# Four attention layers: a merged value operand, a split first weight load, 64 warm-up matmuls and a new order of work

## The chip, the cores and the metric

One Trainium2 chip, all 8 cores. Each core takes 2 of the 16 batches and all weights; the cores don't exchange anything. The metric is device time in microseconds (us) of the slowest core. TensorE (PE in the profile) does the matmuls, VectorE (DVE), ScalarE (ACT) and GpSimd (POOL) the elementwise work, and SyncE (SP) issues the loads.

## What is computed

Four cross-attention layers in a row, each on the result of the one before. Layers 0 and 3 are wide (16 heads of 64, 1024 inner columns), layers 1 and 2 grouped (16 query heads of 16 that share 4 key and value heads, with an RMS norm ahead). The context is the same for all four. The shapes are 128 query rows by 256 channels, and 128 context rows by 512 channels, for each batch. All values are float32.

```python
# layers 0 and 3
q, k, v = x @ Wq, ctx @ Wk, ctx @ Wv                  # 16 heads of 64
logits = einsum('bhqd,bhkd->bhqk', q, k) * 64 ** -0.5 + col_bias
out = softmax(logits) @ v
x = out @ Wo + bo + x
# layers 1 and 2
xn = x * rsqrt(mean(x * x) + 1e-5) * norm_w
q, k, v = xn @ wq, ctx @ wk, ctx @ wv                 # q 16 heads of 16, k and v 4 heads
out = softmax(einsum('btgrd,bsgd->bgrts', q, k) * 0.25) @ v
x = x + out @ wo
```

## The kernel before

**Arithmetic.** A float32 product is made of three float16 ones: each operand is split in a high part (rounded) and a low part (what is left), and TensorE adds high x high, high x low and low x high in PSUM. Only layer 0's queries are multiplied as float32, straight from the staging buffer (line 489): `Wq` of layer 0 is not split.

**Stages.** All work is cut into stages, named `kind.layer.batch.half` and the like. A stage may have a part on several engines. `round.j` makes the high part of weight piece j (ACT or DVE), `prep.j` its low part (DVE or POOL). `query`, `keys`, `vals`, `small` (keys and values of the grouped layers), `turnx`, `turno` (transposes of the input rows and of the attention result) and `proj` (the output projection) fill one of three PSUM banks (`ring`) on PE; ACT reads the high part out of the bank, DVE the low part, and only then is the bank free for the third next user. `keys1.0.1`, `keys2.0.1`, `keys3.0.1`, `keys.0.1` are four quarters of one such stage, and `vals` and `proj` are cut in the same way.

**One attention step.** For each (layer, batch, half): `score` (PE) makes rough scores, DVE takes their maxima over the keys in a reduction (line 983), `shift` transposes them (line 658) and ACT or DVE copies them out; `expo` (PE, lines 678 and 687) makes the exact scores less the maximum; ACT takes the exponential twice, as float32 and as float16 (`exphi`), and DVE or POOL makes the low part (`expo` on those engines, lines 1007 and 1109). `mix` (PE, line 717) multiplies by the values, of which a column of ones gives the sum. DVE then takes the reciprocal of the sum (line 1017) and multiplies by it (line 1023), which gives `o_rows`. There is one `mix_bank`: the next `mix` waits until DVE has done that. A grouped `mix` has 24 matmuls (2 units of 4 heads, 3 products of high and low) with 17 columns each, and there are 8 such stages, `mix.1.0.0` to `mix.2.1.1`. A wide one has 12 matmuls with 65 columns.

**Loads.** SP issues 31 pieces of at most 512 KB in the order of `PIECES` into 12 staging slots: x (0), Wq of layer 0 (1, 2), the context (3), Wk (4 to 7) and Wv (8 to 11) of layer 0, the grouped keys and values (12, 13), Wo (14, 15), the grouped wq, wo, wq (16 to 18), and layer 3 (19 to 30). From piece 12 on a load waits until its slot has been read.

**Order.** Each engine runs its stages in an order written out by hand in `ORDER`. Nothing is reordered while the kernel runs, so a stage that waits holds up all that stands behind it on its engine. `WARM_UP` is 0: TensorE's first real work is layer 0's queries, in the order 0, 3, 2, 1, and each needs x and its 512 KB piece of `Wq`. POOL's setup begins with a clear of `tokens` and of `ones`.

## Time and profile before

| | us |
|---|---|
| median of 3 runs | 141.61 (140.64 to 142.22) |
| the profiled execution, its time | 140.22 |
| span of its slowest core, from first to last instruction | 138.3 |
| spans of all 8 cores | 136.4 to 138.3 |
| TensorE busy in that span | 122.9 (89%) |
| VectorE, ScalarE, GpSimd busy | 99.6, 81.6, 72.5 |

The time of an execution has 1.9 us around the span. The profiled one was 1.39 us faster than the median. A busy time of TensorE counts each matmul until its modelled end, so that pipelined matmuls overlap and the busy time does not tell their spacing; the spacing is read from the start times in the timeline. All stages of one kind have one line in the profile (line 483 is the three-product matmul of queries, keys and values), and tile names tell them apart.

### The profile page before, as it was taken

What the parts mean: (1) busy time and instruction counts of PE and PEld (TensorE: products, weight loads), DVE (VectorE), ACT (ScalarE), POOL (GpSimd) and SP (SyncE); (2) the same over time, 40 slices, a digit from 0 to 9 for tenths busy, and PEclk for the clock granted to TensorE, in tenths of its full rate; (3) what the DMA queues carried; (4) which work ended last, traced back from release to release, by engine and by line L of the source; (5) the groups of instructions that cost most, each with busy time, mean ns of one, the idle gap of its engine ahead of it and who ended that gap; (6) DMA issues with size and microseconds to landing.
All of it is one profiled execution on the core that took longest, in us unless ns stands there. A gap on an engine that the chain in (4) does not pass through costs nothing.

```text
span 138.3 us, 4193 instructions; the slowest of 8 cores (136.4 to 138.3 us)
## 1 busy us (share of the span) xinstructions
PE 122.9 (89%) x1701; PEld 94.3 (68%) x1710; DVE 99.6 (72%) x203; ACT 81.6 (59%) x158; POOL 72.5 (52%) x71
## 2 busy tenths in 40 slices
...
GB/s 88 227 303 296 308 341 337 328 336 299 346 326 334 302 213 32 5 0 0 5 5 2 0 5 152 0 5 0 2 5 7 0 5 0 5 0 5 0 43 38
DMA packets 5223, 16.27 MB, mean 118 GB/s; under 512 B 722, under 2 KB 980, under 8 KB 5204
## 3 DMA queue, kind: packets, MB, share of 16 engines
...
q8 instruction: 14, 0.23, 0.7%
q14 instruction: 5, 0.04, 0.1%
q10 hardware_dynamic: 12, 0.00, 0.0%
HBM read 15.73 MB, written 0.26 MB: 116 GB/s over the span
## 4 chain that ended last, share of the span: by engine, by line
PE 60%; DMA 19%; DVE 7%; ACT 3%; SPq 3%; issue 3%; POOL 2%; DVEq 0%; POOLq 0%
PE ring L483 26%; DMA staging<-weights 19%; PE ring L736 9%; PE mix_bank L717 8%; PE expo_bank L678 7%; PE ring L726 3%; SPq L459 3%; PE expo_bank L687 2%; DVE shift_in_True L983 2%; POOL expo_lo L1109 2%; PE max_banks L658 2%; PE max_banks L642 1%; PE ring L583 1%; PE max_banks L651 1%; PE max_banks L645 1%
## 5 line engine op out<-in xcount | busy, mean ns | idle before, releaser
L1109 POOL TENSOR_TENSOR expo_lo<-expo,expo_hi 128x512 f16<-128x512 f32 x25 | 29.1, 1175 | 21.5 <-ACT expo_hi L841 14.5
L833 ACT ACTIVATE expo<-expo_bank 128x512 f32<-128x512 f32 x32 | 18.3, 597 | 7.3 <-PE expo_bank L687 7.3
L483 PE MATMUL ring<-ctx_t_hi,w_k_hi 128*128 128x256 f16 x64 | 17.4, 273 | 0.0
L483 PE MATMUL ring<-ctx_t_hi,w_k_lo 128*128 128x256 f16 x64 | 17.4, 273 | 0.0
L483 PE MATMUL ring<-ctx_t_lo,w_k_hi 128*128 128x256 f16 x64 | 17.4, 272 | 0.0
L841 ACT ACTIVATE expo_hi<-expo_bank 128x512 f16<-128x512 f32 x28 | 16.5, 602 | 0.0
L1072 POOL TENSOR_TENSOR w_v_lo<-staging,w_v_hi 128x1024 bf16<-128x1024 f32 x4 | 8.6, 2161 | 8.7 <-ACT w_v_hi L748 7.3
L483 PE MATMUL ring<-w_v_hi,ctx_t_lo 128*128 128x512 f16 x32 | 12.1, 379 | 0.5
L489 PE MATMUL ring<-staging 128*128 128x256 f32 x32 | 9.9, 475 | 3.0 <-DMA staging<-weights 3.0
L983 DVE TENSOR_REDUCE shift_in_True<-max_banks 128x8 f32<-128x1024 f32 x8 | 9.7, 1218 | 3.7 <-PE max_banks L645 3.7
L748 ACT ACTIVATE queries_hi<-ring 128x512 f16<-128x512 f32 x8 | 4.7, 593 | 12.7 <-PE ring L489 9.9
L483 PE MATMUL ring<-w_v_hi,ctx_t_hi 128*128 128x512 f16 x32 | 12.2, 381 | 0.0
L983 DVE TENSOR_REDUCE shift_in_False<-max_banks 128x8 f32<-128x1024 f32 x8 | 9.8, 1224 | 3.3 <-PE max_banks L651 3.3
L1072 POOL TENSOR_TENSOR w_k_lo<-staging,w_k_hi 128x1024 bf16<-128x1024 f32 x5 | 11.3, 2267 | 0.9 <-ACT w_k_hi L748 0.9
L489 PEld LDWEIGHTS ring<-staging 128*128 128x128 f32 x32 | 7.7, 248 | 4.5 <-issue 3.2
L1023 DVE TENSOR_TENSOR o_rows<-mix_bank,inv_sum 128x256 f32<-128x256 f32 (+1 forms) x24 | 9.1, 380 | 1.4
L1017 DVE RECIPROCAL inv_sum<-mix_bank 128x4 f32<-128x4 f32 (+1 forms) x24 | 4.5, 188 | 7.1 <-PE mix_bank L717 7.1
L748 ACT ACTIVATE o_t_hi<-ring 128x256 f16<-128x256 f32 (+1 forms) x14 | 6.6, 476 | 5.1 <-PE ring L726 4.9
L483 PE MATMUL ring<-x_t_hi,w_q_hi 128*128 128x128 f16 x48 | 8.5, 220 | 0.8 <-DVE vals_lo L860 0.8
L736 PE MATMUL ring<-w_o_hi,o_t_hi 128*128 128x256 f16 x32 | 8.8, 273 | 0.2
L736 PE MATMUL ring<-w_o_lo,o_t_hi 128*128 128x256 bf16 x32 | 8.7, 273 | 0.0
L736 PE MATMUL ring<-w_o_hi,o_t_lo 128*128 128x256 f16 x32 | 8.7, 273 | 0.0
(169 smaller groups left out, 386.6 us busy)
## 6 DMA issues: line engine op xcount, KB each, us to landing
...
staging<-weights SPq DMA_DIRECT2D x3, 256.0 KB, 12.0
...
staging<-x_turned SPq DMA_DIRECT2D x1, 256.0 KB, 3.0
x_in<-x_rows SPq DMA_DIRECT2D x1, 256.0 KB, 12.3
bo<-out_bias SPq DMA_DIRECT2D x1, 256.0 KB, 11.9
...
tokens<-token_ids ACTq DMA_DIRECT2D x2, 0.1 KB
```

What stands on the lines that cost most here:

```text
L483: mm = nc.tensor.matmul(dst, lhs(a, c), rhs(b, c), start=c == 0 and a + b == 0, stop=c == chunks - 1 and a == 1)
L489: mm = nc.tensor.matmul(dst, lhs(c), rhs(c), start=c == 0, stop=c == chunks - 1)
L678: nc.tensor.matmul(expo_bank[x][:, cols], lhs, rhs, start=j + k + q == 0, stop=False)
L717: mm = nc.tensor.matmul(mix_bank[:, col:col + dv], probs[:, j * P:(j + 1) * P], rhs, start=j + p + v == 0 and x == xs[0], stop=j == HPU - ...
L736: mm = nc.tensor.matmul(dst[:, 0:C], o_t[b][a][:, c, :], w_o[w][:, c, :] if wide else w_og[w][:, l - 1, c, :], start=c + a + w == 0, stop= ...
L748: return nc.scalar.activation(dst, src, ACT.Copy, scale=scale)
L833: nc.scalar.activation(expo[:, n % P_LANES, :], expo_bank[n % 2][:, :], ACT.Exp).then_inc(exped, 1)
L841: nc.scalar.activation(expo16[0][:, n % P16_LANES, :], expo_bank[n % 2][:, :], ACT.Exp).then_inc(exp_hi["act"], 1)
L983: nc.vector.tensor_reduce(at, max_banks[:, :].rearrange("p (x h k) -> p x h k", x=2, h=HPU), axis=AX.X, op=ALU.max, negate=True).then_inc( ...
L1023: nc.vector.tensor_tensor(dst, src[:, :, 0:dv], inv.broadcast_to([P, heads, dv]), ALU.mult).then_inc(normed, len(xs))
L1072: op = nc.gpsimd.tensor_tensor(lo, src, hi, ALU.subtract)
L1109: nc.gpsimd.tensor_tensor(lo, expo[:, n % P_LANES, :], hi, ALU.subtract).then_inc(split_pool, 1)
```

## The change

Four edits.

1. The grouped values' high part (16 columns), the ones (1) and the low part (16) lie in one operand of 33 columns. A grouped `mix` multiplies the high probabilities by all 33 and the low ones by the first 17, 16 matmuls in place of 24. Its high and low sums stand in separate columns of the bank, and DVE adds them: a copy of 128 columns out of PSUM, an addition, and then the multiplication as before, with two waits of DVE on itself more.
2. The first piece of `Wq` is loaded by two DMAs: the first 256 of its 512 columns in each of two row chunks (256 KB, rows of 1 KB), which is all that `query.0.0` needs, and then the rest.
3. 64 matmuls of 128 x 128 x 128 on a float16 tile of differing numbers run ahead of all else on TensorE. POOL makes the tile in its setup (an index pattern and a conversion, in place of the clear of `ones`).
4. All four orders are new. TensorE has the same 169 stages. The queries go 0, 1, 2, 3, and then the keys 0, 1, 2, 3. Nine parts leave ACT and eight come to it; 14 leave DVE and 16 come; seven `expo` leave POOL and three come, with `prep.10`, `prep.25` and `prep.29`.

```diff
-WARM_UP, WARM_ROWS = (0, 128)
+WARM_UP = 64
 ORDER = {
     "pe": """
-        masks.0 query.0.0 bias.0 query.0.3 query.0.2 query.0.1 keys1.0.1 keys2.0.1 keys3.0.1 keys.0.1 keys1.0.0 keys2.0.0 keys3.0.0
-        keys.0.0 keys1.0.3 keys2.0.3 keys1.0.2 keys3.0.3 keys2.0.2 score.0.0.0 vals1.0.0.0 keys3.0.2 keys.0.3 shift.0.0.0 keys.0.2
...
+        masks.0 query.0.0 query.0.1 query.0.2 query.0.3 bias.0 keys1.0.0 keys2.0.0 keys3.0.0 keys.0.0 keys1.0.1 keys2.0.1 keys3.0.1
+        keys1.0.2 keys.0.1 keys2.0.2 keys1.0.3 keys2.0.3 keys3.0.2 score.0.0.0 keys3.0.3 keys.0.2 keys.0.3 shift.0.0.0 expo.0.0.0
+        vals1.0.0.0 vals1.0.0.1 vals2.0.0.1 score.0.0.1 vals3.0.0.1 vals2.0.0.0 vals3.0.0.0 shift.0.0.1 expo.0.0.1 vals.0.0.1
+        vals.0.0.0 vals1.0.1.0 vals2.0.1.0 vals3.0.1.0 score.0.1.0 vals1.0.1.1 vals2.0.1.1 mix.0.0.0.0 vals3.0.1.1 vals.0.1.1
+        shift.0.1.0 mix.0.0.0.1 vals.0.1.0 expo.0.1.0 turno.0.0.0 mix.0.0.1.0 score.0.1.1 small.1 shift.0.1.1 mix.0.0.1.1 small.2
...
-        shift.1.1.1 expo.1.1.1 proj.1.0 mix.1.1.0 keys1.3.3 keys2.3.3 keys3.3.3 mix.1.1.1 keys.3.3 turno.1.1.0 vals1.3.0.1
...
+        vals.3.1.0 expo.1.1.1 proj.1.0 mix.1.1.0 keys1.3.3 keys2.3.3 keys3.3.3 mix.1.1.1 keys.3.3 turno.1.1.0 turnx.2.0 proj.1.1
...
     "act": """
...
-        round.12 round.13 keys.0.3 keys.0.2 round.14 expo.0.0.0.0 expo.0.0.0.1 exphi.0.0.0.1 exphi.0.0.0.0 vals.0.1.0 round.17
-        shift.0.0.1 expo.0.0.1.0 expo.0.0.1.1 exphi.0.0.1.0 vals.0.0.0 exphi.0.0.1.1 shift.0.1.0 vals.0.1.1 expo.0.1.0.0
...
+        query.0.0 query.0.1 round.4 query.0.2 round.6 query.0.3 round.7 keys.0.0 bias.0 round.8 keys.0.1 round.10 round.11 keys.0.2
+        keys.0.3 expo.0.0.0.0 round.12 expo.0.0.0.1 round.14 round.15 shift.0.0.1 round.16 expo.0.0.1.0 vals.0.0.0 round.17
+        expo.0.0.1.1 vals.0.0.1 round.18 exphi.0.0.1.1 round.20 exphi.0.0.1.0 vals.0.1.0 expo.0.1.0.0 round.19 vals.0.1.1 turno.0.0.0
...
     "dve": """
-        extras.c extras.0 extras.q extras.3 round.3 query.0.0 query.0.3 round.5 prep.5 prep.4 query.0.2 query.0.1 prep.7 prep.8
...
-        mix.0.0.0.1 score.0.1.1 mix.0.0.1.0 small.1 mix.0.0.1.1 turno.0.0.0 mix.0.1.0.0 turno.0.0.1 small.2 mix.0.1.0.1 proj.0.0
-        expo.0.1.1.1 mix.0.1.1.0 front.1.0 mix.0.1.1.1 turno.0.1.0 turnx.1.0 turno.0.1.1 query.1.0 score.1.0.0 proj.0.1 prep.25
...
+        extras.c extras.0 extras.3 round.3 query.0.0 query.0.1 extras.q prep.4 round.5 prep.5 query.0.2 query.0.3 keys.0.0 prep.7
+        prep.8 keys.0.1 round.9 prep.9 score.0.0.0 shift.0.0.0 keys.0.2 keys.0.3 exphi.0.0.0.0 score.0.0.1 exphi.0.0.0.1 prep.14
...
+        mix.0.1.0.0 turno.0.0.1 small.2 expo.0.1.1.0 mix.0.1.0.1 proj.0.0 mix.0.1.1.0 front.1.0 mix.0.1.1.1 turno.0.1.0 turnx.1.0
...
     "pool": """
-        prep.3 ones.0 ones.1 ones.3 prep.6 prep.11 prep.12 prep.13 expo.0.0.0.1 prep.17 expo.0.0.0.0 expo.0.1.0.0 prep.23 prep.21
...
+        ones.0 ones.1 ones.3 prep.3 prep.6 prep.10 prep.11 prep.12 prep.17 prep.13 expo.0.0.1.0 prep.21 prep.20 expo.0.1.0.0
...
-                sp.dma_start(staged(j), src).then_inc(slot_loaded[slot(j)], 16)
+                if j == FIRST_WQ:
+                    dst, src = (t.rearrange("p (c n) -> p c n", c=XC) for t in (staged(j), src))
+                    sp.dma_start(dst[:, :, 0:2 * P], src[:, :, 0:2 * P]).then_inc(first_units_loaded, 16)
+                    sp.dma_start(dst[:, :, 2 * P:], src[:, :, 2 * P:]).then_inc(slot_loaded[slot(j)], 16)
+                else:
+                    sp.dma_start(staged(j), src).then_inc(slot_loaded[slot(j)], 16)
...
-            pe.wait_ge(pool_ready, ONES_READY)
+            pe.wait_ge(pool_ready, HEAT_READY)
             for _ in range(WARM_UP):
-                nc.tensor.matmul(mix_bank[:, 0:P], ones[0:WARM_ROWS, :], ones[0:WARM_ROWS, :], start=True, stop=True)
+                nc.tensor.matmul(mix_bank[:, 0:P], heat[:, :], heat[:, :], start=True, stop=True)
...
+                        if s[2] == 0:
+                            wait_landed(piece("x", 0))
+                            pe.wait_ge(first_units_loaded, 16)
+                        else:
+                            wait_landed(piece("x", 0), piece("q", 0, s[2] // 2))
...
+
+                        for x in xs:
+                            k = UNIT[(l, b, h, x)]
+                            rhs = vals_g[:, b, l - 1, 2 * h + x, :]
+                            pe.wait_ge(*exp_hi_by((l, b, h, x)))
+                            for p, wide_rhs in enumerate((rhs, rhs[:, 0:HD_GROUP + 1])):
+                                if p == 1:
+                                    pe.wait_ge(*split_of(("expo", l, b, h, x)))
+                                for j in range(HPU):
+                                    col = (x * HPU + j) * (2 * HD_GROUP + 1)
+                                    mm = nc.tensor.matmul(mix_bank[:, col:col + (2 - p) * HD_GROUP + 1], expo16[p][:, k % P16_LANES, j * P:(j + 1) * P], wide_rhs,
+                                                          start=j + p + x == 0, stop=j == HPU - 1 and p + x == 2)
+                    for x in xs if wide else ():
...
                     nc.vector.reciprocal(inv, src[:, :, dv:dv + 1]).then_inc(inverted, len(xs))
+                    if not wide:
+
+                        nc.vector.tensor_copy(low_g[:, 0:heads, :], src[:, :, dv + 1:2 * dv + 1]).then_inc(lowered, 1)
+                        dve.wait_ge(lowered, GROUP_MIXES.index(s[1:]) + 1)
+                        nc.vector.tensor_tensor(both_g[:, 0:heads, :], src[:, :, 0:dv], low_g[:, 0:heads, :], ALU.add).then_inc(added, 1)
+                        dve.wait_ge(added, GROUP_MIXES.index(s[1:]) + 1)
                     dve.wait_ge(inverted, n + len(xs))
                     if wide:
...
-                    nc.vector.tensor_tensor(dst, src[:, :, 0:dv], inv.broadcast_to([P, heads, dv]), ALU.mult).then_inc(normed, len(xs))
+                    nc.vector.tensor_tensor(dst, src[:, :, 0:dv] if wide else both_g[:, 0:heads, :], inv.broadcast_to([P, heads, dv]), ALU.mult).then_inc(normed, len(xs))
...
-            ready(nc.gpsimd.memset(ones[:, :], 1.0))
+            ready(nc.gpsimd.iota(heat_i[:, :], pattern=[[37, P]], base=0, channel_multiplier=19))
+            ready(nc.gpsimd.tensor_copy(heat[:, :], heat_i[:, :]))
```

## Rows read from the trace of the kernel before

**Rows 1.** The page's head.

```profile
span 138.3 us, 4193 instructions; the slowest of 8 cores (136.4 to 138.3 us)
```

**Rows 2.** Windows: stretch, its us, each engine's busy us (instructions), PEclk, DMA share, GB/s.

```profile
0.00:7.35 7.35, 0.23 (x1) 0.20 (x2) 4.09 (x17) 1.28 (x1) 2.70 (x15) 1.00 0.69 165
7.35:12.39 5.04, 5.04 (x12) 3.96 (x13) 4.59 (x13) 0.60 (x1) 0.15 (x1) 1.00 1.01 306
12.39:17.14 4.75, 4.75 (x23) 3.97 (x21) 2.95 (x5) 2.56 (x4) 3.76 (x7) 1.00 0.96 299
...
20.00:40.00 20.00, 18.73 (x197) 12.47 (x198) 15.07 (x17) 13.62 (x24) 9.71 (x8) 1.00 0.99 326
...
60.00:110.00 50.00, 48.32 (x749) 36.19 (x753) 36.01 (x74) 32.08 (x68) 28.76 (x22) 1.00 0.04 13
```

**Rows 3.** Waits of TensorE: us in total, times, longest us.

```profile
PE expo_bank L687 <- ACT shift L748: 1.1, 1, 1.1
...
PE ring L726 <- DVE o_rows L1023: 0.9, 3, 0.5
PE mix_bank L717 <- issue: 0.9, 1, 0.9
PE ring L483 <- DVE vals_lo L860: 0.8, 1, 0.8
```

**Rows 4.** Timeline of the opening: start us, us, engine, line, operation [idle before <- releaser].

```profile
0.74 0.38 SPq L459 DMA_DIRECT2D staging<-x_turned  x1
...
2.88 0.24 POOL L1058 IOTA col_i<- 128x128 int32 x1
...
3.17 16.09 SPq L459 DMA_DIRECT2D staging<-weights  x12
...
7.35 3.75 PE L489 MATMUL ring<-staging 128*128 128x256 f32 x8 [2.95 <-DMA staging<-weights]
...
11.39 0.69 DVE L873 CAST ctx_t_hi<-staging 128x1024 f16<-128x1024 f32 x1 [0.17 <-DMA staging<-ctx_turned]
...
14.31 1.05 ACT L748 ACTIVATE w_k_hi<-staging 128x1024 f16<-128x1024 f32 x1
...
15.77 1.22 DVE L880 TENSOR_TENSOR w_k_lo<-staging,w_k_hi 128x1024 bf16<-128x1024 f32 x1
...
17.14 0.27 PE L483 MATMUL ring<-ctx_t_hi,w_k_hi 128*128 128x256 f16 x1
```

**Rows 5.** From issue to landing: the page's x, and piece 4, issued at 3.17.

```profile
staging<-x_turned SPq DMA_DIRECT2D x1, 256.0 KB, 3.0
...
DMA to landing us min/median/max: 9.7/9.7/9.7
```

**Rows 6.** Timeline of TensorE around the grouped mix at 69.44 us.

```profile
69.44 0.26 PE L717 MATMUL mix_bank<-vals_g_hi,expo_hi 128*128 128x17 f16 x4
...
70.06 0.22 PE L483 MATMUL ring<-x_t_hi,w_q_hi 128*128 128x128 f16 x1
...
70.72 0.27 PE L483 MATMUL ring<-ctx_t_hi,w_k_hi 128*128 128x256 f16 x1
```

**Rows 7.** Timeline of VectorE behind the grouped mix that ended near 99.7 us.

```profile
99.75 0.20 DVE L1017 RECIPROCAL inv_sum<-mix_bank 128x8 f32<-128x8 f32 x1
100.06 0.29 DVE L1023 TENSOR_TENSOR o_rows<-mix_bank,inv_sum 128x128 f32<-128x128 f32 x1
```

**Rows 8.** Timeline, all engines, at the waits of TensorE in layers 0 and 1.

```profile
36.19 1.06 ACT L748 ACTIVATE w_og_hi<-staging 128x1024 f16<-128x1024 f32 x1 [1.38 <-DMA staging<-weights]
...
57.03 0.68 DVE L1007 TENSOR_TENSOR expo_lo<-expo,expo_hi 128x512 f16<-128x512 f32 x1
...
58.37 0.28 PE L717 MATMUL mix_bank<-vals_hi,expo_hi 128*128 128x65 f16 x4 [0.88 <-issue]
...
84.82 0.41 PE L726 MATMUL ring<-ident,o_rows 128*128 128x128 f32 x2 [0.18 <-DVE o_rows L1023]
```

**Rows 9.** One step of the chain that ended last: start us, us, what.

```profile
41.33 0.78 PE expo_bank L678 x24
```

More of the change, by code:

```diff
@@ L83 @@
[L83 to L86 removed]
+        vals1.3.1.0 keys3.3.2 mix.1.0.1 shift.1.1.0 expo.1.1.0 score.1.1.1 keys.3.2 vals2.3.1.0 vals3.3.1.0 shift.1.1.1 turno.1.0.0
@@ new lines @@
+        keys1.3.1 keys2.3.1 keys3.3.1 mix.2.1.1 keys.3.1 query.3.0.0 turno.2.1.0 query.3.0.1 score.3.0.0 proj.2.1 shift.3.0.0
+        turnx.3.1 expo.3.0.0 score.3.0.1 query.3.1.0 shift.3.0.1 expo.3.0.1 mix.3.0.0.0 score.3.1.0 query.3.1.1 mix.3.0.0.1
+        shift.3.1.0 expo.3.1.0 mix.3.0.1.0 score.3.1.1 turno.3.0.0 mix.3.0.1.1 shift.3.1.1 expo.3.1.1 mix.3.1.0.0 turno.3.0.2
+        proj0.3.0 mix.3.1.0.1 turno.3.0.3 proj1.3.0 mix.3.1.1.0 turno.3.1.0 proj2.3.0 proj.3.0 mix.3.1.1.1 proj0.3.1 turno.3.1.2
@@ L87 @@
+        turno.3.1.3 proj1.3.1 proj2.3.1 proj.3.1
     """,
     "act": """
-        query.0.0 query.0.3 round.4 round.6 query.0.2 round.7 query.0.1 round.8 keys.0.1 keys.0.0 round.10 round.9 bias.0 round.11
-        round.12 round.13 keys.0.3 keys.0.2 round.14 expo.0.0.0.0 expo.0.0.0.1 exphi.0.0.0.1 exphi.0.0.0.0 vals.0.1.0 round.17
-        shift.0.0.1 expo.0.0.1.0 expo.0.0.1.1 exphi.0.0.1.0 vals.0.0.0 exphi.0.0.1.1 shift.0.1.0 vals.0.1.1 expo.0.1.0.0
-        exphi.0.1.0.0 expo.0.1.0.1 round.21 round.23 vals.0.0.1 exphi.0.1.0.1 small.1 turno.0.0.0 shift.0.1.1 small.2 expo.0.1.1.0
@@ L110 @@
-        score.1.0.1 front.1.1 expo.1.0.0.0 shift.1.0.1 turnx.1.1 keys.3.0 query.1.1 expo.1.0.1.0 score.1.1.0 mix.1.0.0 round.26
-        score.1.1.1 exphi.1.1.0.0 mix.1.0.1 keys.3.2 shift.1.1.1 turno.1.0.0 vals.3.1.0 proj.1.0 prep.18 mix.1.1.0 expo.1.1.1.1
-        mix.1.1.1 front.2.0 keys.3.3 prep.29 turno.1.1.0 turnx.2.0 vals.3.0.1 proj.1.1 query.2.0 front.2.1 score.2.0.1 turnx.2.1
-        shift.2.0.1 vals.3.0.0 score.2.0.0 exphi.2.0.1.0 query.2.1 score.2.1.0 exphi.2.0.0.0 shift.2.1.0 mix.2.0.1 score.2.1.1
@@ new lines @@
+        turno.0.1.1 query.1.0 score.1.0.0 proj.0.1 score.1.0.1 front.1.1 expo.1.0.0.0 shift.1.0.1 turnx.1.1 keys.3.0 mix.1.0.0
+        query.1.1 expo.1.0.1.1 score.1.1.0 mix.1.0.1 score.1.1.1 keys.3.2 exphi.1.1.0.0 turno.1.0.0 shift.1.1.1 vals.3.1.0 proj.1.0
+        expo.1.1.1.0 mix.1.1.0 expo.1.1.1.1 front.2.0 mix.1.1.1 keys.3.3 turno.1.1.0 turnx.2.0 proj.1.1 query.2.0 front.2.1
+        score.2.0.1 shift.2.0.1 turnx.2.1 vals.3.0.0 score.2.0.0 exphi.2.0.1.0 query.2.1 shift.2.0.0 score.2.1.0 mix.2.0.1
```

111 lines of the change are left out of this document (53 added, 58 removed).

## The prediction

> **What bounds the kernel now.** I read four views in this order. The windows show TensorE nearly always busy once it runs: 48.3 of 50 us in the grouped layers [rows 2]. So a microsecond counts if it comes off TensorE's own work or off a wait of TensorE. The list of its waits gives the second kind: 1.1, 0.9, 0.9 and 0.8 us after the opening, and no more above 0.5 by name except at layer 3's end [rows 3]. The timeline of the opening gives the rest: TensorE has nothing to do until `Wq`'s first piece lands at 7.35 us, works on layer 0's queries until about 16.9, and starts the keys at 17.14 [rows 4]. The opening is the largest item. Its queries run slowly at first: 12 matmul records in the 5.04 us from 7.35 on, and 23 in the next 4.75 [rows 2]. That is 0.42 us a record (256 columns in two passes, 1.2 GHz) and then 0.21 (2.4 GHz), though the granted clock reads 1.00 in both: that column tells nothing of this step, the spacing does. TensorE had been idle before, but for one tiny transpose.
>
> **Edits 2 and 3, the opening.** POOL's index pattern costs 0.24 us [rows 4]; the conversion isn't in the trace, and I take 0.3, the kind of the pattern itself (bounds 0 and 1.0). With POOL's setup beginning near 0.9 the tile is ready at about 1.6 us. At the low level 128 columns take 0.107 us, at the high one 0.056: twelve such matmuls filled 0.66 us [rows 6]. If the clock rises 5.04 us after the first matmul, as here, 47 warm-ups are done by 6.64 and the other 17 take 0.95, so the warm-up ends at 7.6. Bounds: all at the high level 5.2, all at the low one 8.45. The half piece of `Wq` is no limit: x landed at 0.74 + 3.0 = 3.74 [rows 4, 5] and the whole 512 KB at 7.35, so half of it should be there by 5.5.
>
> From 7.6 the queries run at the high level: 8 records of 0.216 are 1.73 us a unit, so units 0 to 2 end at 12.8. Unit 3 needs unit 0's bank; VectorE holds `round.3` ahead of it, which waits for the context at 11.39 [rows 4], so the bank is free at 12.75 and unit 3 ends at 14.5, `bias.0` at 14.8. `keys.0.0` also needs piece 4: it lands at 3.17 + 9.7 = 12.87 [rows 4, 5], ACT rounds it in 1.05, VectorE finishes unit 1 and `extras.q` (0.7) by then, and `prep.4` takes 1.22 [rows 4]: ready at 15.4. So the keys start at 15.5 in place of 17.14: **-1.6 us**. After that the landings are ahead of the four key units. Bounds: 15.3 if nothing but landing, rounding and splitting counts (-1.8), and +1.1 in a rival below. The extra issue and rows of 1 KB where there were 4 KB could delay all landings; the 16 DMA engines are busy at a share of about 1 anyway [rows 2], so only the size of the rows counts, for 512 KB, and I allow 0.5 us.
>
> **Edit 1, the grouped mixes.** TensorE spends 70.06 - 69.44 = 0.62 us on 24 matmuls [rows 6], 26 ns each for 17 columns, which at 2.4 GHz would be 7 ns: something other than columns sets this. 33 columns would be 14 ns and stay under it, so a matmul less saves 26 ns and a wider one costs nothing (bound: 7 ns more on half of them, 0.4 us in all). 8 stages less 8 matmuls: 64 x 26 = **-1.6 us**. VectorE pays for it. Now it takes 0.60 us from the reciprocal to the end of `o_rows` [rows 7]. To this come a copy and an addition of 128 columns, each near the 0.29 of the multiplication, and one more wait on itself, 0.11 (from the reciprocal's end at 99.95 to 100.06): 0.69 us a stage, 5.5 in all. VectorE's load in layers 1 and 2 goes from 36.0 of 50 us [rows 2] to 40.6. Behind the addition on its engine stand `score`, `keys`, `vals` and `proj` parts; TensorE waits on it at the next `mix` (its bank) and at `turno`. I read the new TensorE order for what lies between. `mix.1.1.0` to `mix.1.1.1` has three quarters of a key unit (18 matmuls of 0.11, 2.0 us), `mix.2.0.1` to `mix.2.0.0` about 1.7, `mix.2.1.0` to `mix.2.1.1` 2.2, and the first `turno` of a pair has 3 or 1.6: all cover 1.3 us. Only `mix.1.1.1` to `turno.1.1.0` has one quarter, 0.66 us. TensorE already waits there, 0.18 us at 84.82 [rows 8], so the whole 0.69 is added: **+0.7 us**. If the cover fails everywhere it is 5.5.
>
> **Edit 4, the order.** Three waits have a cause that the order states. At 37.4 TensorE had stood 1.1 us [rows 3] for `shift.0.0.1`, which ACT ran only behind `round.17`, and that behind the landing of the grouped wo at 36.17 [rows 8]. The new order has this shift ahead of `round.16` and `round.17`. What is late next is `expo.0.0.1.1`, which feeds `expo.0.1.0` and `mix`, with some eight quarters of values between: **-1.1 us**. At 58.37 TensorE had stood 0.88 for the bank, because VectorE made `expo.0.1.1.1`'s low part (0.68) ahead of `mix.0.1.1.0` [rows 8]. That part is POOL's now: I take **-0.6**, since about 0.3 of latency stays. The 0.8 at `query.2.0` (for the bank of `vals.3.0.1`) goes, but `proj.1.1` and `query.2.0` now stand right behind `turno.1.1.0` and `turnx.2.0`, whose results they need. I take 0, with 0.8 both ways. The remaining moves shift some 2 us of work between engines, none of which is full, and I can find no wait that they must cause.
>
> **Sum.** -1.6 - 1.6 + 0.7 - 1.1 - 0.6 = -4.2. Against the profiled execution, 138.3 of span [rows 1] and 140.22 of time, that is 136.0. The median of before is 1.39 above that execution, which gives 137.4. A hand-written order on shorter stages will leave some new small waits; each of the old ones was 0.2 to 1.1, so I add 0.4: **137.8 us**, 2.7% faster.
>
> **Rivals.**
>
> *The landings set layer 0 (10%).* In the new order ACT rounds piece 20 ahead of `exphi.0.0.1.0`, and `expo.0.1.0` on TensorE waits for that. Pieces 18 to 20 are 1.3 MB behind the landing at 36.17; at 326 GB/s [rows 2] they are in at 40.2, and with 1.05 and 0.6 on ACT the stage is free at 41.9. TensorE gets there at 15.5 + (41.33 - 17.14 - 1.1) [rows 9] + 3.3 (the values and mixes now ahead of it) = 41.9. It is on the edge. For it: the weights are on the chain to 36 us. Against it: only a landing 2.7 us late would eat what the start and the shift gain. Then 140.5, no change.
>
> *VectorE's longer step is on the path (9%).* If the orders are so tight that all 5.5 us count and not 0.7, the time is 137.8 + 4.8 = 142.6, still within 1% of before. For it: three waits on `o_rows` now [rows 3]. Against it: the work between, above.
>
> *The warm-up doesn't warm (4%).* If the clock rises only after 5 us of queries, the queries start at 8.45 in place of 7.35 and end as much later: +1.1 in place of -1.6, 140.5, no change. For it: nothing; the engine's records don't tell a warm-up from a query.
>
> *The granted clock falls (7%).* This is the one that ends slower. Eight cores now start dense matmuls on differing numbers at once. If the grant falls, every us of TensorE-bound time from 17 to 120 is stretched, 1.0 us for each percent; it decides from a mean of 0.95, where it costs 5.4 and gives 143.2. I price it at 0.93: 145.5. Against it: the same eight cores run dense matmuls for 100 us now and the grant reads 1.00 in each window [rows 2]. The Trainium skill, page "TensorE: Matmul & The Clock Gate", Part 1, speaks against this change: it says that a peak-current limit takes a die to 13/16 of the clock soon after a third core starts dense matmuls, and that it depends on the data, so that all-ones operands would not trip it. By that rule the whole TensorE-bound stretch would be some 23% longer, before and after alike; the trace of before does not agree with it.
>
> **How the numbers follow.** The forecast has 70%, its own range 135.5 to 140.0: the landing, the conversion and the two-sided 0.8 give 1.8 each way, and small waits the rest. The three middle rivals (23%) end at 140.5 to 142.6. The range is 135.4 to 141.8, which leaves out the last of VectorE's case and the clock's, and some of the forecast's tails. Faster by over 1% (under 140.2) 0.70, within 1% (about what a measurement of this kernel can tell) 0.23, slower 0.07.
>
> **What would show it.** The warm-up: 64 matmuls from 1.6 us, whose spacing falls from 0.107 to 0.056 before their end, queries 0.21 apart from the first record, and first keys at 15.5. The mixes: 16 matmuls in 0.42 us, and 1.29 us from VectorE's reciprocal to the end of `o_rows`. The order: no wait of TensorE over 0.5 us near 37 and 58, and 0.9 before `turno.1.1.0`. `expo.0.1.0` starts near 42 with all four value stages done. I am wrong if keys start after 16.5, if waits on `o_rows` sum to over 3 us, or if the new order's own waits in layer 0 pass 2 us.

## The result and the profile after

| | before | changed |
|---|---|---|
| median, same chip | 141.12 us (140.37 to 142.22, 4 executions) | 145.9 us (144.93 to 148.85, 4 executions) |
| ratio | | 1.0311, 95% interval 1.0253 to 1.0369: slower |
| profiled execution, its time | 140.22 us | 148.85 us |
| spans of the 8 cores | 136.4 to 138.3 us | 140.8 to 147.0 us |
| granted clock, mean of a core | 0.998 to 1.000 | 0.965 to 0.988 |

The forecast was 137.8 us and its range ended at 141.8. The profiled execution of the changed kernel had one core, 5, that lost 3 us to a late context in the opening and no other did, so core 0 (141.5 us) is read here. A ratio, here and below, is to the kernel before on the same chip, and leaves out executions in which the cores of one die took longer at a lower granted clock, or that took over 1.5% more than the fastest of their kernel; a median has all of them, so the two can differ.

The list of TensorE's waits on core 0, from 10 us on: us in total, times, longest.

```profile
PE ring L751 <- DVE o_rows L1055: 3.2, 1, 3.2
PE mix_bank L742 <- issue: 1.7, 2, 1.4
PE max_banks L675 <- DVE shift_in_True L1008: 0.9, 2, 0.6
PE ring L496 <- DVE w_k_lo L905: 0.9, 1, 0.9
PE ring L761 <- DVE o_t_lo L885: 0.8, 1, 0.8
PE mix_bank L731 <- POOL expo_lo L1144: 0.5, 1, 0.5
```

Against [rows 3] one line stands out. The first transpose of layer 1's second batch, `turno.1.1.0` (line 751), waits 3.2 us, where [rows 8] had 0.18. It does so on all eight cores. Three timelines of core 0 show why: TensorE's, VectorE's and GpSimd's.

```profile
84.32 0.27 PE L496 MATMUL ring<-ctx_t_hi,w_k_lo 128*128 128x256 f16 x1
87.81 0.41 PE L751 MATMUL ring<-ident,o_rows 128*128 128x128 f32 x2 [3.22 <-DVE o_rows L1055]
```

```profile
82.47 0.29 DVE L1055 TENSOR_TENSOR o_rows<-both_g,inv_sum 128x128 f32<-128x128 f32 x1
...
83.28 2.25 DVE L977 TENSOR_SCALAR x_norm<-x_res,inv_rms 128x256 f32<-128x256 f32 x1
85.46 0.19 DVE L1043 RECIPROCAL inv_sum<-mix_bank 128x8 f32<-128x8 f32 x1
85.58 0.23 DVE L1046 COPY low_g<-mix_bank 128x128 f32<-128x128 f32 x1
85.84 0.29 DVE L1048 TENSOR_TENSOR both_g<-mix_bank,low_g 128x128 f32<-128x128 f32 x1
86.22 1.44 DVE L1055 TENSOR_TENSOR o_rows<-both_g,inv_sum 128x128 f32<-128x128 f32 x1
```

```profile
83.27 2.12 POOL L1105 TENSOR_TENSOR w_v_lo<-staging,w_v_hi 128x1024 bf16<-128x1024 f32 x1 [0.88 <-ACT w_v_hi L773]
85.35 2.17 POOL L1105 TENSOR_TENSOR w_o_lo<-staging,w_o_hi 128x1024 bf16<-128x1024 f32 x1
```

The same multiplication took 0.29 us at 82.47 and 1.44 at 86.22. The normalisation (line 977) took 2.25 us where the kernel before, on its core 0, had 0.34:

```profile
84.19 0.34 DVE L952 TENSOR_SCALAR x_norm<-x_res,inv_rms 128x256 f32<-128x256 f32 x1
```

Each of the two long ones ends 0.14 us behind a GpSimd subtraction (83.27 + 2.12 = 85.39, then 85.53; 85.35 + 2.17 = 87.52, then 87.66). Between the two, three operations that read PSUM took their usual time beside the second subtraction. So VectorE's operations whose operands all lie in SBUF seem to stand until GpSimd's running operation is done. The new order put `prep.26` and `prep.29` right behind `rms.2.0` on GpSimd, beside exactly these two.

Windows of core 0 (as [rows 2]) show what the idle time brought with it. The granted clock falls to half behind a wait: after the 1.4 us at 54.8 to 56.2, and again after the 3.2 us. The last line is core 1.

```profile
54.00:58.00 4.00, 2.28 (x35) 1.65 (x33) 3.31 (x7) 2.17 (x5) 1.56 (x3) 1.00 0.28 111
58.00:61.00 3.00, 2.84 (x13) 2.04 (x14) 2.25 (x6) 2.05 (x5) 3.00 (x2) 0.50 0.00 0
...
84.32:87.66 3.34, 0.27 (x3) 0.00 (x0) 3.21 (x6) 0.60 (x1) 3.19 (x2) 1.00 0.00 0
88.00:92.00 4.00, 3.19 (x23) 2.52 (x22) 1.73 (x5) 1.41 (x5) 0.23 (x1) 0.59 0.00 0
```

```profile
88.00:95.00 7.00, 5.71 (x28) 3.60 (x28) 3.30 (x8) 1.90 (x6) 0.95 (x2) 0.51 0.00 0
```

0.59 over 4 us is 4 x 0.41 = 1.6 us of full speed lost on core 0, on top of the wait, and 7 x 0.49 = 3.4 us on core 1. The fall behind 56 us came on core 0 alone; the second on all eight.

The 1.4 us wait has the same neighbour: VectorE's `expo.0.1.1.0` takes 1.66 us instead of 0.68, beside GpSimd's operation of the same kind. That one ends at 54.96, and VectorE's at 55.50, so nearly all of VectorE's own 0.68 came behind it. In the opening a cast of two columns takes 1.02 us and holds up `prep.4`. VectorE's two lines, then GpSimd's two:

```profile
13.70 1.02 DVE L913 CAST bias_hi<-bias_cols 128x2 f16<-128x2 f32 x1
...
53.84 1.66 DVE L1032 TENSOR_TENSOR expo_lo<-expo,expo_hi 128x512 f16<-128x512 f32 x1
```

```profile
12.56 2.13 POOL L1105 TENSOR_TENSOR ctx_t_lo<-staging,ctx_t_hi 128x1024 f16<-128x1024 f32 x1 [6.48 <-DVE ctx_t_hi L898]
...
53.80 1.16 POOL L1144 TENSOR_TENSOR expo_lo<-expo,expo_hi 128x512 f16<-128x512 f32 x1 [0.51 <-ACT expo_hi L866]
```

The warm-up itself went as forecast. TensorE in the opening, core 0 (compare [rows 4]):

```profile
1.56 6.22 PE L535 MATMUL mix_bank<-heat 128*128 128x128 f16 x64 [1.56 <-POOL heat L1084]
...
7.92 7.14 PE L502 MATMUL ring<-staging 128*128 128x256 f32 x32
...
16.27 0.27 PE L496 MATMUL ring<-ctx_t_hi,w_k_hi 128*128 128x256 f16 x1 [0.89 <-DVE w_k_lo L905]
```

### The profile page after: what moved, and what is told of

Read it like the earlier page. It is cut to its first block, busy times and chain, and to the rows that moved or that the text cites. A ratio compares the mean times of both kernels' runs of the same rounds, so it can differ in the third digit from the quotient of the medians.

```text
span 147.0 us, 4217 instructions; the slowest of 8 cores (140.8 to 147.0 us)
## 1 busy us (share of the span) xinstructions
PE 129.7 (88%) x1710; PEld 99.3 (68%) x1710; DVE 109.9 (75%) x220; ACT 82.8 (56%) x158; POOL 74.9 (51%) x70
## 2 busy tenths in 40 slices
DMA packets 5623, 16.27 MB, mean 111 GB/s; under 512 B 738, under 2 KB 1508, under 8 KB 5604
## 4 chain that ended last, share of the span: by engine, by line
PE 64%; DVE 18%; DMA 7%; issue 5%; ACT 2%; SPq 1%; POOL 0%; DVEq 0%; ACTq 0%; POOLq 0%
PE ring L496 30%; PE ring L761 9%; PE expo_bank L695 8%; DMA staging<-ctx_turned 7%; PE mix_bank L742 4%; PE ring L751 3%; DVE w_k_lo L905 3%; DVE shift_in_True L1008 2%; PE expo_bank L704 2%; DVE w_v_lo L905 2%; DVE o_rows L1055 2%; PE max_banks L675 2%; PE mix_bank L731 2%; PE max_banks L659 1%; DVE queries_lo L885 1%
## 5 line engine op out<-in xcount | busy, mean ns | idle before, releaser
L1144 POOL TENSOR_TENSOR expo_lo<-expo,expo_hi 128x512 f16<-128x512 f32 x21 | 24.5, 1177 | 27.4 <-ACT expo_hi L866 19.6
L1105 POOL TENSOR_TENSOR w_v_lo<-staging,w_v_hi 128x1024 bf16<-128x1024 f32 x6 | 13.9, 2318 | 7.7 <-ACT w_v_hi L773 7.7
L496 PE MATMUL ring<-w_v_lo,ctx_t_hi 128*128 128x512 bf16 x32 | 12.4, 388 | 0.0
L1105 POOL TENSOR_TENSOR w_k_lo<-staging,w_k_hi 128x1024 bf16<-128x1024 f32 x5 | 10.7, 2142 | 3.1 <-ACT w_k_hi L773 2.0
L502 PE MATMUL ring<-staging 128*128 128x256 f32 x32 | 8.8, 434 | 2.9 <-DVE queries_lo L885 2.9
L751 PE MATMUL ring<-ident,o_rows 128*128 128x128 f32 x40 | 7.1, 288 | 3.6 <-DVE o_rows L1055 3.6
L773 ACT ACTIVATE keys_hi<-ring 128x512 f16<-128x512 f32 x8 | 4.8, 599 | 9.1 <-PE ring L496 9.1
L502 PEld LDWEIGHTS ring<-staging 128*128 128x128 f32 x32 | 6.6, 212 | 4.3 <-DVE queries_lo L885 3.3
L885 DVE SCALAR_TENSOR_TENSOR o_t_lo<-ring,o_t_hi 128x256 f16<-128x256 f32 (+1 forms) x14 | 7.3, 532 | 2.6 <-ACT o_t_hi L773 2.5
L773 ACT ACTIVATE w_k_hi<-staging 128x1024 f16<-128x1024 f32 x6 | 6.4, 1062 | 5.1 <-DMA staging<-weights 5.1
```

The source lines that it names most:

```text
L496: mm = nc.tensor.matmul(dst, lhs(a, c), rhs(b, c), start=c == 0 and a + b == 0, stop=c == chunks - 1 and a == 1)
L502: mm = nc.tensor.matmul(dst, lhs(c), rhs(c), start=c == 0, stop=c == chunks - 1)
L751: mm = nc.tensor.transpose(dst[:, (c - first) * P:(c - first + 1) * P], o_rows[:, b, c * P:(c + 1) * P], ident[:, :])
L773: return nc.scalar.activation(dst, src, ACT.Copy, scale=scale)
L885: return nc.vector.scalar_tensor_tensor(out=dst, in0=src, scalar=scale, in1=hi, op0=ALU.mult, op1=ALU.subtract)
L1105: op = nc.gpsimd.tensor_tensor(lo, src, hi, ALU.subtract)
```

## The experiments

Theory A: VectorE's operations on SBUF operands stand behind GpSimd's. Theory B: VectorE's step, longer by edit 1, is itself the loss. The first four expectations call them theory 1 and theory 2, and theory 3 is that the warm-up disturbs the clock. Theories C and D are on the fall of the clock to 0.81 that the later runs showed.

**Moving the two subtractions.** The changed kernel, GpSimd's order altered.

```diff
-rms.2.0 prep.26 prep.29 rms.2.1
+rms.2.0 rms.2.1 prep.26 prep.29
```

> The changed kernel with one move in GpSimd's order: the low parts of pieces 26 and 29 stand behind rms.2.1 in place of ahead of it, so GpSimd is idle while VectorE makes x_norm and o_rows of layer 1's second batch. Theory 1 (these two VectorE operations, whose operands all lie in SBUF, cannot run while GpSimd's long subtraction does: 2.25 and 1.44 us in place of 0.35 and 0.29): both are back at 0.35 and 0.29, TensorE's wait of 3.2 us before turno.1.1.0 falls to 0.9 or less, its clock no longer drops behind it (3.4 us at half speed, 1.7 lost), so 3.5 to 4.5 us less: 141.4 to 142.4. Theory 2 (VectorE's longer normalisation as such is what costs): nothing changes beyond 0.5 us. Theory 3 (the warm-up disturbs the clock): the mean granted clock stays at 0.976 on most cores and the time within 0.5 us.

Measured: 142.63 us, ratio 1.0131 (1.0045 to 1.0218). The normalisation takes 0.35 us and the multiplication 0.29, the waits on `o_rows` sum to 1.0 us in two, and the clock is back at 0.988 to 1.0. Moving two instructions gives back more than half of the loss, by the ratios 1.8 of 3.1%; the median is 0.2 us above the forecast. One of the 4 executions, at 154.23 us, had two cores at a mean clock of 0.84, of which more below. They now hold the next normalisation, and TensorE waits 0.9 us for that one. VectorE, then GpSimd, core 0:

```profile
83.98 0.35 DVE L977 TENSOR_SCALAR x_norm<-x_res,inv_rms 128x256 f32<-128x256 f32 x1
...
85.50 0.29 DVE L1055 TENSOR_TENSOR o_rows<-both_g,inv_sum 128x128 f32<-128x128 f32 x1
...
89.86 2.21 DVE L977 TENSOR_SCALAR x_norm<-x_res,inv_rms 128x256 f32<-128x256 f32 x1
```

```profile
89.80 2.12 POOL L1105 TENSOR_TENSOR w_v_lo<-staging,w_v_hi 128x1024 bf16<-128x1024 f32 x1
```

**The sum in PSUM.** The changed kernel with `both_g` in spare columns of the mix bank, so that the multiplication has one operand in PSUM again.

```diff
+both_g = mix_bank[:, 3 * P:4 * P].rearrange("p (h d) -> p h d", h=2 * HPU)
```

> The changed kernel, but the sum of the high and low halves is written to a free part of the mix bank in PSUM, so that the last multiplication reads PSUM and not SBUF alone. GpSimd's order is untouched. Theory 1: o_rows takes 0.29 us in place of 1.44 while GpSimd is busy, x_norm still 2.25; TensorE's wait falls from 3.2 to about 2.0 us, and the clock perhaps no longer drops: 1.2 to 2.9 us less. Theory 2: the chain of four operations is as long as before, nothing changes (under 0.3 us).

Measured: 144.72 us, ratio 1.0311 (1.0213 to 1.0409). The multiplication takes 0.29 us and the longest wait is 2.1 us instead of 3.2; the normalisation still takes 2.25. So 1.1 us of the wait was the multiplication's. By the ratio nothing was gained, though by the medians 1.2 us: the intervals are too wide to tell.

**No warm-up, and no merged operand.** `WARM_UP = 0` in the changed kernel; and edits 2 to 4 without edit 1.

> The changed kernel without its 64 warm-up matmuls. Theory 3 (they disturb the clock, or take a share of a power budget): faster than the changed kernel, by 1 us or more, and the granted clock back at 1.00. Theory 1: the two later drops of the clock stay, and the opening is slower (queries at half speed from 6 us on, keys about 1 us later): 0.5 to 1.5 us slower than the changed kernel.

> The changed kernel (split load, warm-up, new order) with the grouped mix of before: two operands, 24 matmuls, one multiplication out of PSUM. Theory 1: o_rows is back at 0.29 us, x_norm of layer 1 still 2.25; TensorE's wait before turno.1.1.0 falls from 3.2 to about 1.4 us (1.15 of blocked and 0.69 of added work gone); TensorE does 1.6 us more. 0.5 to 2 us faster than the changed kernel, more if the clock no longer drops. Theory 2 (the longer step costs wherever it stands): 4 us or more faster. If the order alone is at fault: no change beyond 1 us.

Measured: 145.87 us, ratio 1.0358 (1.0256 to 1.0459) without the warm-up, with the same clock of 0.974 to 0.988: it neither causes the loss nor gains anything that can be measured. So theory 3 falls. Without edit 1, 141.81 us, ratio 1.0006 (0.9952 to 1.006). In 2 of its 10 executions, at 155 us, two or four cores had a mean clock of 0.84; the other eight took 139.84 to 143.46 us, 1.005 of the kernel before in the median.

By the time alone this is theory B's forecast (4 us or more faster), and it is not what theory A said either. A expected the normalisation at 2.25 us still and a wait of 1.4 before `turno.1.1.0`. The normalisation took 0.34 or 0.35 us on all eight cores, and core 0 waited 0.18 us. VectorE, then GpSimd, core 0 of the run without edit 1:

```profile
82.19 0.34 DVE L964 TENSOR_SCALAR x_norm<-x_res,inv_rms 128x256 f32<-128x256 f32 x1
```

```profile
82.50 2.13 POOL L1085 TENSOR_TENSOR w_v_lo<-staging,w_v_hi 128x1024 bf16<-128x1024 f32 x1 [0.88 <-ACT w_v_hi L760]
```

Here the normalisation starts 0.31 us ahead of GpSimd's subtraction and escapes it. In the changed kernel it starts 0.01 us behind it (83.28 and 83.27) and is held for 1.9. So edit 1 has a part in both holds: it takes the multiplication's PSUM operand away, and with its longer step VectorE comes to the normalisation 0.3 us later against the subtraction. The order makes the meeting possible; without edit 1 it doesn't come about.

**Each edit on the kernel before.** Edit 1 alone, edit 4 alone, edits 2 and 3, and edits 1 to 3.

> The kernel before with the merged operand alone (edit 1), its orders, loads and warm-up unchanged. Theory A (VectorE operations whose operands all lie in SBUF stand still while GpSimd works): the multiplication is now such an operation, and the price is due only where GpSimd is at work beside it. The grouped stage loses 64 matmuls of 26 ns, 1.6 us, and pays about 0.7 at the first transpose of layer 1's second batch, and up to 1 more where a GpSimd subtraction or a low part of exponentials of 1.2 to 2.1 us runs: 139.5 to 141.5 us against 140.7. Theory B (the longer VectorE step itself is the loss, 0.69 us on each of 8 stages): 143 to 145 us, with a wait of over 2 us before that transpose though the order is the old one.

> The kernel before with the four new orders alone (edit 4). Theory A: the normalisation of layer 2's rows is still held for about 2 us by GpSimd's low part of the grouped value weights, since that comes from the order, but the attention result is made from PSUM and not held: the wait before the first transpose of layer 1's second batch is 1.3 us and not 3.5, and the opening is the old one, so 142 to 143.5 us against 140.7. Theory B (the order costs nothing by itself, only the longer step does): 140 to 141 us.

> The kernel before with the split first load and the 64 warm-up matmuls alone (edits 2 and 3), old order. Its second query unit needs the last third of the query weights, so the queries start 0.3 to 1.8 us earlier at most and run at 0.21 us a matmul from the first. If the start of the keys sets the rest (my forecast): 139.4 to 140.2 us. If the landings or the rounding and splitting of the weights behind set layer 0: keys start up to 1 us earlier and the time is 140.3 to 141 us, no change.

> Edits 1, 2 and 3 with the old order: the changed kernel with edit 4 undone. Theory A (the new order puts GpSimd's long subtractions beside VectorE's short steps): most of the loss is gone, no wait of over 2 us before the first transpose of layer 1's second batch, granted clock 0.99 or more, 139 to 141.5 us. Theory B (the longer step is the loss): 143 to 145 us. If the granted clock falls through the matmuls themselves, it falls here too.

Edit 1 alone: 146.16 us, ratio 1.0361 (1.0319 to 1.0403). That is above theory B's 143 to 145 even, and my theory A's 139.5 to 141.5 missed. But the trace has A in it: on core 4 the wait on `o_rows` is longest where four low parts follow each other on GpSimd. VectorE, GpSimd and TensorE:

```profile
103.40 1.17 DVE L1041 TENSOR_TENSOR o_rows<-both_g,inv_sum 128x128 f32<-128x128 f32 x1
```

```profile
99.89 4.54 POOL L1129 TENSOR_TENSOR expo_lo<-expo,expo_hi 128x512 f16<-128x512 f32 x4 [0.76 <-DVE expo_hi L1011]
```

```profile
104.72 0.41 PE L737 MATMUL ring<-ident,o_rows 128*128 128x128 f32 x2 [1.54 <-DVE o_rows L1041]
```

99.89 + 4.54 = 104.43, and the multiplication ends at 104.57. Waits on `o_rows` sum to 3.5 us from 60 to 112 us there, and on five of the eight cores the clock was at half for some us (0.974 to 0.988 in the mean).

Edit 4 alone: 142.98 us, ratio 1.0132 (1.0097 to 1.0167). The time lies where A put it, but by luck: the normalisation that A had held took 0.35 us, and no wait on `o_rows` passed 0.4. What TensorE waited for more than in the kernel before lies elsewhere: 1.4 us before a wide `mix` on cores 0, 1, 3 and 4, 1.0 before a projection on all eight, and more in the opening on the two slowest cores. That edits 2 to 4 together cost nothing that can be measured and edit 4 alone 1.3% was measured on two chips; what edits 2 and 3 give back there is not settled. Edits 2 and 3 together: 155.08 us, a miss for both forecasts. In each of 5 executions two to six cores fell to a mean clock of about 0.84, and the other cores, whose spans are 137.2 to 142.5 us, show no gain. Edits 1 to 3: 158.87 us with the same fall in 3 of 4, and 149.8 us in the fourth, so that the old order doesn't save the change; both theories' forecasts, 139 to 141.5 and 143 to 145, missed.

**The hold by itself.** In one execution, behind the whole work of the kernel before, seven VectorE operations with GpSimd idle, then the same seven beside back-to-back GpSimd subtractions. The operations appended are no part of the kernel.

```diff
+for op in probes():
+    link(nc.vector.tensor_copy(dve_gap[:, 0:P], mix_bank[:, 0:P]))
+    link(op())
...
+for k, op in enumerate(probes()):
+    dve.wait_ge(probe_pool, k + 1)
+    link(nc.vector.tensor_copy(dve_gap[:, 0:P], mix_bank[:, 0:P]))
+    link(op())
...
+for k in range(8):
+    nc.gpsimd.tensor_tensor(staging[3 + k][:, :], pool_in[:, :], pool_in[:, :], ALU.subtract).then_inc(probe_pool, 1)
```

> The kernel before with a measurement appended: after all its work VectorE does seven short operations on all-SBUF or PSUM operands with GpSimd idle, and then the same seven, each begun while GpSimd runs one of eight back-to-back subtractions of 1024 columns from SBUF to SBUF (2.1 us each in the kernel). The appended work adds some 25 us to the end and is no part of the kernel. Theory A: the multiplication of two SBUF operands, the scaling of an SBUF operand (the form of the layer norm) and the rounding of an SBUF operand to float16 take up to 2 us beside GpSimd where they take 0.2 to 0.35 alone, since they last until the subtraction ends; the copy from PSUM, the addition of PSUM and SBUF, and the three-operand form from PSUM take 0.2 to 0.3 both times. Theory B (VectorE was held by something else in the kernel, such as its own queue or a semaphore): all seven take the same time in both rounds. For the reduction of one SBUF operand I have no forecast.

VectorE on core 0, the operations under test. The first four lines have GpSimd idle, the others have it at work:

```profile
135.92 0.29 DVE L1048 TENSOR_TENSOR staging<-staging 128x128 f32<-128x128 f32 x1
...
137.22 0.35 DVE L1050 TENSOR_SCALAR staging<-staging,minus_half 128x256 f32<-128x256 f32 x1
...
137.94 0.23 DVE L1051 CAST x_t_hi<-staging 128x128 f16<-128x128 f32 x1
...
139.83 0.29 DVE L1054 TENSOR_REDUCE staging<-staging 128x1 f32<-128x128 f32 x1
...
141.88 1.76 DVE L1048 TENSOR_TENSOR staging<-staging 128x128 f32<-128x128 f32 x1
...
144.00 0.29 DVE L1049 TENSOR_TENSOR staging<-mix_bank,staging 128x128 f32<-128x128 f32 x1
...
145.82 1.57 DVE L1050 TENSOR_SCALAR staging<-staging,minus_half 128x256 f32<-128x256 f32 x1
...
147.75 1.47 DVE L1051 CAST x_t_hi<-staging 128x128 f16<-128x128 f32 x1
...
149.58 0.29 DVE L1052 COPY staging<-mix_bank 128x128 f32<-128x128 f32 x1
...
151.42 0.29 DVE L1053 SCALAR_TENSOR_TENSOR x_t_hi<-mix_bank,staging 128x128 f16<-128x128 f32 x1
...
153.27 0.29 DVE L1054 TENSOR_REDUCE staging<-staging 128x1 f32<-128x128 f32 x1
```

```profile
141.60 14.95 POOL L1141 TENSOR_TENSOR staging<-staging 128x1024 f32<-128x1024 f32 x8
```

GpSimd's eight take 14.95 / 8 = 1.87 us each, so the first ends at 143.47, and the multiplication of two SBUF operands at 141.88 + 1.76 = 143.64. It, the scaling and the cast are held to the end of the running subtraction. The three with a PSUM operand are not, nor is the reduction of one SBUF operand. That VectorE is held in this way is shown, in the forms forecast.

**Does the tile's content matter?** Edits 2 and 3 with a tile of ones, and each of the two edits alone.

```diff
-ready(nc.gpsimd.iota(heat_i[:, :], pattern=[[37, P]], base=0, channel_multiplier=19))
-ready(nc.gpsimd.tensor_copy(heat[:, :], heat_i[:, :]))
+ready(nc.gpsimd.memset(heat_i[:, :], 1))
+ready(nc.gpsimd.memset(heat[:, :], 1.0))
```

> The kernel before with edits 2 and 3, as in the run that undid edits 1 and 4, but the warm-up tile is filled with ones in place of differing numbers. In that run the granted clock read 0.81 from the middle of the keys on, on two to six cores, in each of five executions. Theory C (64 matmuls on differing numbers, begun on all eight cores at the same instant, draw the current that lowers the grant): with equal numbers the grant is 1.00 on all cores and the time is 140 to 141 us. Theory D (it is the earlier start of dense work on all cores, whatever the numbers): 0.81 again on some cores in most executions, 153 to 156 us.

> The kernel before with the 64 warm-up matmuls alone (edit 3). Theory D1: the granted clock reads 0.81 on some cores in most executions, 153 to 156 us. Theory D2: 1.00 everywhere. If the keys start as early as the landing of piece 4 or 5 allows and this set the rest, 139.5 to 140.2 us; if the landings set it, 140.5 to 141.2 us, no change. If neither edit alone brings the 0.81, it takes both.

> The kernel before with the split first load alone (edit 2). With edits 2 and 3 together the granted clock read 0.81 from 21 us on, on two to six cores, in every execution, whether the warm-up tile held differing numbers or ones. Theory D1 (the warm-up brings it): here the grant is 1.00 everywhere and the time is 140 to 141.3 us, since the start of the keys hardly moves. Theory D2 (the earlier start of the real queries brings it): 0.81 on some cores in most executions, 153 to 156 us.

Ones: 155.26 us, all 6 executions with cores at 0.84 in the mean, so theory C falls. The warm-up alone had them in 6 of 10, the split load alone in 4 of 10; neither D1 nor D2 is right alone, and the more of the two the more often. In some 70 executions of the kernel before, run beside these, there was none. In the executions without the fall, the warm-up is worth a ratio of 0.9999 (0.9962 to 1.0035) and the split load 1.0041 (0.999 to 1.0091). Windows of the warm-up alone, core 2, which ended at 151.9 us:

```profile
21.00:23.00 2.00, 2.00 (x19) 1.71 (x18) 2.00 (x3) 1.00 (x2) 0.00 (x0) 0.88 1.01 348
23.00:40.00 17.00, 16.74 (x159) 10.00 (x161) 10.46 (x12) 11.18 (x20) 9.23 (x7) 0.81 1.00 340
60.00:110.00 50.00, 47.69 (x629) 34.19 (x632) 33.59 (x68) 28.74 (x62) 22.25 (x17) 0.81 0.05 12
```

The clock goes to 0.81 at 22 us and stays. In this execution cores 2 to 5 fell and cores 0, 1, 6 and 7 did not; which cores it takes changes from one execution to the next. In all 28 executions that have this fall, with whatever edits, it took cores by pairs: 0 and 1, 2 and 3, 4 and 5, 6 and 7. What starts it is not settled.

**Repairing the change.** All four edits, the sum in PSUM, and GpSimd's two subtractions each held until VectorE has normalised; then the same without the warm-up.

```diff
+YIELD_TO = {26: ("front", 2, 0), 29: ("front", 2, 1)}
...
-rms.2.0 prep.26 prep.29 rms.2.1
+rms.2.0 prep.26 rms.2.1 prep.29
...
+if j in YIELD_TO:
+    pool.wait_ge(dve_fronted, count("dve", ("front",), YIELD_TO[j]))
```

> The changed kernel, all four edits, with the sum of the high and low columns written to spare columns of the mix bank, and GpSimd's subtractions of weights 26 and 29 each held back until VectorE has normalised the rows of the batch ahead of it. Theory A: both normalisations take 0.35 us, no result of attention in the grouped layers is held by these two, TensorE's wait before the first transpose of layer 1's second batch is about 0.9 us, no grouped wait comes in place of it, the granted clock doesn't fall there, and the time is 140.5 to 142 us against 145.9: what is left above the kernel before is layer 0's. Theory B (the longer step): 143 us or more.

> The repaired changed kernel (sum in the mix bank, GpSimd's two subtractions held back) without the 64 warm-up matmuls. With them one execution in four had two cores at a granted clock of 0.84. Theory D1: no execution has a core under 0.97 for more than the few us behind a wait, and the median is 141 to 142.5 us, as with the warm-up in its undisturbed executions. If the warm-up is worth what I forecast, 1.6 us less the later landings' share, it is 143 us or more.

Measured: 142.32 us in the median of 4, just above A's range: three at 140.28 to 142.68 and one at 152.73 with two cores at 0.84. Without the warm-up 140.84 us in 10 executions, none with such cores: ratio 1.0014 (0.9977 to 1.0051). Both normalisations take 0.35 us and the longest wait on `o_rows` is 0.7. So without the holds nothing measurable is left of the 3.1%. The waits of layer 0 remain, 1.7 us at `mix.0.1.1.x` and 0.9 at the keys; the grouped layers pay for them: from the first grouped `mix` to the last, core 0 takes 37.7 us against 39.7 in the kernel before.

**A version from both.** The old orders up to layer 1's first query, the new ones behind it with the same two holds, without edits 1 to 3; then with edit 1 and its sum in PSUM.

> None of edits 1 to 3. The old orders up to layer 1's first query, the new orders behind it, with weight 18's subtraction put in behind layer 1's scores, and GpSimd's subtractions of weights 26 and 29 held back behind VectorE's normalisations. If the new order's loss lies in layer 0 and in the held normalisation, the grouped stage is 44 to 45 us where it was 46.2 and all else is as before: 138.5 to 140 us against 140.9. If the old layer 0 and the new rest don't fit (weights rounded or subtracted too late), 141 us or more.

> The spliced orders (old up to layer 1's first query, new behind it, the two subtractions held back), with edit 1 and its sum in the mix bank, without edits 2 and 3. Theory A: TensorE saves 64 matmuls of 26 ns, 1.6 us, in the grouped layers, and gives back 0.7 to 1.2 at the first transposes of layer 1's second batch, since nothing of the sum is held by GpSimd: 139 to 140.2 us, 0.3 to 1.2 under the spliced kernel's 140.2. Theory B (VectorE's longer step costs more than TensorE gains even where nothing holds it): 141 us or more.

Measured: 140.25 us, ratio 0.9961 (0.9924 to 0.9998), and with edit 1 139.82 us, ratio 0.9921 (0.9879 to 0.9964). That is the fastest of all, 0.8% ahead of the kernel before, and inside its forecast; the first missed its own by 0.25 us. With edit 1, waits on `o_rows` sum to 1.2 us. The merged operand costs nothing here; the gain of 0.4% between the two is not clear of their intervals.

**Edit 1 without the hold, in the old order.**

> The kernel before with edit 1 alone and its sum in spare columns of the mix bank, old orders. Edit 1 alone cost 5.3 us, with waits before three transposes of grouped layers of up to 1.9 us start to start, two of them behind a multiplication held by GpSimd (0.75 and 1.17 us where 0.29 is its own time). Theory A: the multiplication takes 0.29 us everywhere, these two waits are 0.4 and 0.9 shorter, the granted clock doesn't fall behind them, and the time is 141 to 143 us. Theory B (the loss in the old order is VectorE's longer step alone): 144.5 us or more, as with the sum in SBUF.

Measured: 143.85 us, ratio 1.0168 (1.013 to 1.0207), above A's 143 and below B's 144.5. The multiplication is 0.29 us in all eight stages on core 0. From 60 to 112 us its waits on `o_rows` sum to 2.2 us, against 0.4 in the kernel before, and it waits 1.3 us for the mix bank, against none. So of the 3.6% that edit 1 costs in the old order, 1.9 are the hold and the clock behind it. The other 1.7 are the longer step, net of what TensorE saves. Both theories have a part in the old order.

## Why the prediction was wrong

**Edit 1, VectorE's side (+0.7 forecast).** This step failed: that only the added 0.69 us would be paid, at one transpose. I named the place rightly, `turno.1.1.0`, and the step's own length: reciprocal to `o_rows` is 81.71 to 82.76 where nothing holds it, 1.05 us against 1.29 forecast. But I took the multiplication's 0.29 us over from PSUM to SBUF, and never asked what ran on GpSimd at that moment, nor what the later VectorE would now run beside. The wait was 3.2 us in place of 0.9. Of it, 1.1 goes when the multiplication reads PSUM, and 2.5 when neither operation meets a subtraction; the clock at half cost 1.6 more on core 0 and over 3 on core 1. The sign of edit 1 as a whole was wrong, 4.3 us slower in the new order (1.0311 less 1.0006, of 141) where I had 0.9 faster.

The Trainium skill has the rule. Its page "SBUF — State Buffer", section "SBUF: two separate sides", says that VectorE and GpSimd share a pair of ports under an exclusive lock, taken for a whole instruction by whichever is first, and that it concerns VectorE operations in a two-port mode or with two SBUF inputs. The probe agrees in each of its seven operations. The kernel before shows it too: on its core 0 two subtractions on VectorE took 1.72 us at 80.42, beside a GpSimd operation, and 0.76 at 41.80, with GpSimd idle since 40.17.

```profile
80.42 1.72 DVE L880 TENSOR_TENSOR w_q_lo<-staging,w_q_hi 128x256 bf16<-128x256 f32 x2
```

```profile
80.55 1.31 POOL L1109 TENSOR_TENSOR expo_lo<-expo,expo_hi 128x512 f16<-128x512 f32 x1 [1.09 <-ACT expo_hi L841]
```

**Edit 1, TensorE's side (-1.6).** Right. Timeline of TensorE on core 0, as [rows 6]:

```profile
69.64 0.27 PE L731 MATMUL mix_bank<-vals_g,expo_hi 128*128 128x33 f16 x4
69.76 0.24 PE L731 MATMUL mix_bank<-vals_g,expo_lo 128*128 128x17 f16 x4
69.86 0.25 PE L731 MATMUL mix_bank<-vals_g,expo_hi 128*128 128x33 f16 x4
```

Four take 0.10 to 0.12 us whatever their 33 or 17 columns, 16 about 0.43.

**Edits 2 and 3 (-1.6).** The warm-up did what I said, and the queries ran at 0.22 us from the first; the gain did not arrive. The keys started at 16.27 on core 0 and at 16.6 in the median of the cores, against 17.0 before: 0.4 and not 1.6. `prep.4` began at 14.91, behind a cast held for 1.02 us by GpSimd. The failed part is "ready at 15.4": the chain of VectorE behind the landings, not TensorE's clock, sets the start, and the queries' earlier end became a wait. If the cast alone takes 0.16 us, as the small operations beside it do, the hold cost some 0.86 (an estimate), about all that core 0 is late by; on four other cores VectorE also had the context only at 12.0 us or later, against the 11.39 of [rows 4]. The lower bound of 15.3 was added wrong: 12.87 + 1.05 + 1.22 is 15.14. Without a warm-up the same order starts its keys at 16.9, and the time is the same.

**Edit 4 (-1.7).** Failed. The 1.1 us at `shift.0.0.1` was a wait of the profiled core, and I took a single core's row for all eight. The wait at 58.37 did not shrink: 1.4 us at 56.16, since the low part moved to GpSimd now holds the one that VectorE got in exchange. By itself the order cost 1.3%, with edits 2 and 3 nothing that can be measured.

**Small waits (+0.4).** Too small for a new order. Beside the 3.2 us, core 0 waits 1.7 us before wide mixes (0.9 in the kernel before), 0.9 at the keys (0.4), 0.8 before a projection and 0.5 before a grouped `mix` (neither was there).

**The rivals.** The granted clock did fall, for another reason than I gave: to half behind TensorE's waits, not in dense matmuls. The fall to 0.81 that I argued against exists, though not in the four executions of the changed kernel. The Trainium skill's page "TensorE: Matmul & The Clock Gate", Part 1, gives 13/16 for it, and 0.81 agrees. It has it for a whole die of four cores; here it took pairs. What the page says of all-ones operands is not tested, since behind the warm-up of ones all the work is on real data, and the clock fell there, at about 21 us on core 0. VectorE's longer step on the path came true in part: 1.7% net in the old order, nothing measurable in the spliced one. In the old order that is 2.4 us more where the rival's terms give 5.5 - 1.6 = 3.9; its chance of 9% was too small. The landings and a warm-up that doesn't warm did not come up.
